# Graph attention layer: the mask of equal destinations on ScalarE, and index tables moved in 96 rows

### What is the reference?

```python
h = relu(layernorm(x))
q = h @ Wq + bq; k = h @ Wk + bk; v = h @ Wv + bv        # (nodes, 8 heads, 32)
e = edge_attr @ We
k_j = k[src] + e; v_j = v[src] + e; q_i = q[dst]
alpha = sum(q_i * k_j, -1) / sqrt(32)
ex = exp(alpha - segment_max(alpha, dst)[dst])
alpha = ex / segment_sum(ex, dst)[dst]
out = segment_sum(v_j * alpha, dst) + h @ Ws + bs
return x + out
```

### What was edited?

The mask was one VectorE instruction, a comparison of the destination row with the destination of each partition. It becomes two ScalarE activations: the absolute distance |row - own|, then relu(1 - distance). Destinations are kept multiplied by 2^110, so the distance of different ones is far above 1. The negated destinations are a new small table made by VectorE in step 2. ScalarE makes the mask after the key copy of the step and before the eviction of the second pair of nodes; TensorE waits for it by its own semaphore.

The raw index loads of 97 rows (SyncE's queue) and 1 row (ScalarE's queue) become 96 rows and two single rows; the table writes of 98 rows become 96 and 2. The three bias rows are loaded and split ahead of the weights instead of behind them, and the biases that are spread over all partitions get a semaphore of their own and are combined after the first statistics.

In the diff `segments` with `+` stands in ScalarE's program, the one with `-` stood in VectorE's.

```diff
-        FIRST = (TILES - 1) * P
+        EVEN = TILES // 16 * 16
+        FIRST = EVEN * P
...
             for raw, given, at in RAW:
-                sp.dma_start(raw[0:TILES - 1, :], given[at:at + FIRST].rearrange("(t p) -> t p", p=P))\
+                sp.dma_start(raw[0:EVEN, :], given[at:at + FIRST].rearrange("(t p) -> t p", p=P))\
                     .then_inc(s_raw, 16)
             load_x(0)
-            sp.wait_ge(s_raw, 96)
+            sp.wait_ge(s_raw, 144)
...
-                sp.dma_start(table.rearrange("(t p) -> t p", p=P), raw).then_inc(s_tables, 16)
+                at = table.rearrange("(t p) -> t p", p=P)
+                sp.dma_start(at[0:EVEN, :], raw[0:EVEN, :]).then_inc(s_tables, 16)
+                sp.dma_start(at[EVEN:TILES, :], raw[EVEN:TILES, :]).then_inc(s_tables, 16)
...
             for raw, given, at in RAW:
+                act.dma_start(raw[EVEN:EVEN + 1, :],
+                              given[at + FIRST:at + FIRST + P].rearrange("(t p) -> t p", t=1)).then_inc(s_raw, 16)
                 act.dma_start(raw[TILES - 1:TILES, 0:LAST_EDGES - at],
-                              given[at + FIRST:E].rearrange("(t p) -> t p", t=1)).then_inc(s_raw, 16)
-            act.wait_ge(s_raw, 96)
+                              given[at + FIRST + P:E].rearrange("(t p) -> t p", t=1)).then_inc(s_raw, 16)
+            for k, given in enumerate((bq, bk, bs)):
+                act.dma_start(bias_row[:, k * D:(k + 1) * D], given.rearrange("(a b) -> a b", a=1))\
+                    .then_inc(s_bias_in, 16)
+            act.wait_ge(s_raw, 144)
...
-            for k, given in enumerate((bq, bk, bs)):
-                act.dma_start(bias_row[:, k * D:(k + 1) * D], given.rearrange("(a b) -> a b", a=1))\
-                    .then_inc(s_bias_in, 16)
-            act.dma_start(bias_vk[:, :], bv[:].partition_broadcast(P)).then_inc(s_bias_in, 16)
-            act.dma_start(bias_k_all, bk[:].partition_broadcast(P)).then_inc(s_bias_in, 16)
+            act.dma_start(bias_vk[:, :], bv[:].partition_broadcast(P)).then_inc(s_bias_all, 16)
+            act.dma_start(bias_k_all, bk[:].partition_broadcast(P)).then_inc(s_bias_all, 16)
...
+            def segments(m):
+
+                act.wait_ge(s_row[m % RR], 16 * (m // RR + 1))
+                wait(act, s_sums, m - 1)
+                act.activation(apart[m % 2][:, :], dst_row[m % RR][:, :], ACT.Abs, bias=less_dst[:, m:m + 1])\
+                    .then_inc(s_apart, 1)
+                act.wait_ge(s_apart, m + 1)
+                act.activation(same[m % 2][:, :], apart[m % 2][:, :], ACT.Relu, scale=-1.0, bias=1.0)\
+                    .then_inc(s_same, 1)
...
                 keys(n)
+                for m in weighed_in(n):
+                    segments(m)
                 if b >= 0 and n % GT == 0:
                     turned_scores(b)
...
             shares(GROUPS - 1)
+            for m in range(WEIGHED, TILES):
+                segments(m)
...
+                dve.tensor_scalar(less_dst[:, :], dst_col[:, 1:TILES + 1], -1.0, None, ALU.mult).then_inc(s_less_dst, 1)
...
-            def segments(m):
-
-                dve.wait_ge(s_row[m % RR], 16 * (m // RR + 1))
-                dve.tensor_tensor(same[m % 2][:, :], dst_row[m % RR][:, :],
-                                  dst_col[:, m + 1:m + 2].to_broadcast([P, P]), ALU.is_equal).then_inc(s_same, 1)
...
             def step(n):
                 b = n // GT - 1
                 ahead = n + AHEAD - 1
-                for m in weighed_in(n):
-                    segments(m)
                 low_of_eT(n)
...
+            dve.wait_ge(s_bias_in, 48)
+            dve.tensor_copy(bias_high, bias_row[:, :]).then_inc(s_bias_cut, 1)
+            dve.wait_ge(s_bias_cut, 2)
+            dve.tensor_tensor(bias_low, bias_row[:, :], bias_high.bitcast(F32), ALU.subtract).then_inc(s_bias_cut, 1)
...
             shifts(1)
+            dve.wait_ge(s_bias_all, 32)
+            dve.tensor_tensor(bias_vk[:, :], bias_vk[:, :], bias_k_all, ALU.subtract).then_inc(s_bias_vk, 1)
...
             for m in range(WEIGHED, TILES):
-                segments(m)
                 weigh(m)
...
             def segment_sums(m):
                 pe.wait_ge(s_weighted, m + 1)
+                pe.wait_ge(s_same, m + 1)
```

More of the change, by code:

```diff
@@ L188, in build @@
         weighted = [sb(f"weighted{u}", [P, D]) for u in range(2)]
+        less_dst = sb("less_dst", [P, TILES])
+        apart = [sb(f"apart{u}", [P, P]) for u in range(2)]
         same = [sb(f"same{u}", [P, P]) for u in range(2)]
@@ L267, in build @@
         s_bias_in = sem("bias_row_loaded")
+        s_bias_all = sem("bias_on_all_rows_loaded")
         s_bias_cut = sem("bias_parts_ready")
@@ L329, in build @@
         s_same = sem("same_ready")
+        s_apart = sem("distance_ready")
+        s_less_dst = sem("less_dst_ready")
         s_alphaT = sem("alpha_transposed")
@@ L384, in build @@
         out_rest = out[FULL * GROUP:N, :].rearrange("(p j) d -> p j d", j=RJ)
-        FIRST = (TILES - 1) * P
+        EVEN = TILES // 16 * 16
+        FIRST = EVEN * P
+        assert TILES - EVEN == 2
         RAW = ((raw_dst, dst, 0), (raw_next, dst, 1), (raw_src, src, 0))
@@ L426, in _ @@
             load_x(1)
-            sp.wait_ge(s_tables, 80)
+            sp.wait_ge(s_tables, 128)
             sp.wait_ge(s_flag, 1)
@@ L688, in step @@
                     edge_hT(n + 1)
+            act.wait_ge(s_bias_zero, 2)
+            act.wait_ge(s_bias_cut, 3)
+            act.dma_start(bias2[1:2, :].bitcast(F32), bias_low.bitcast(F32)).then_inc(s_bias2, 16)
             act.wait_ge(s_weights, 16 * 5)
@@ L694, in _ @@
                 act.activation(high[:, :, :], given, ACT.Copy).then_inc(s_w_high, 1)
-            act.wait_ge(s_bias_zero, 2)
-            act.wait_ge(s_bias_cut, 3)
-            act.dma_start(bias2[1:2, :].bitcast(F32), bias_low.bitcast(F32)).then_inc(s_bias2, 16)
             act.wait_ge(s_w_low, 3)
@@ L718, in _ @@
             dve.memset(ones2[0:2, :].bitcast(F32), 1.0).then_inc(s_bias_cut, 1)
-            dve.wait_ge(s_raw, 96)
+            dve.wait_ge(s_raw, 144)
             dve.tensor_scalar(table_f[:, 0, :], raw_dst[:, :], APART, None, ALU.mult).then_inc(s_scaled, 1)
@@ L1012, in _ @@
                     .then_inc(s_w_low, 1)
[L1013 to L1017, removed]
             edge_statistics(0)
```

### Where does the old version spend its time?

How to read it: one execution, slowest core, us unless ns; L and a number is a source line. 1 busy time by engine, 2 the same in 40 slices (tenths; PEclk the granted TensorE clock), 3 DMA queues, 4 the chain that set the end, 5 groups by cost and what they waited for, 6 DMA issues and landing times.

```text
span 892.4 us, 17483 instructions
## 1 busy us (share of the span) xinstructions
PE 836.8 (94%) x6321; PEld 789.0 (88%) x6321; DVE 792.3 (89%) x1839; ACT 542.6 (61%) x1166; POOL 602.5 (68%) x508
## 2 busy tenths in 40 slices
PE   0599999999999999999999999999999999999971
PEld 0589999999999999999999999999999999999950
DVE  2798989999999999999999998998999999989872
ACT  1466766666666666666666666666676666666610
POOL 3555557776776776776776777777777777777454
PEclk9999999999999999999999999999999999999975
DMA  5355566665666676667667667677677676676553
GB/s 156 123 185 175 166 193 176 181 199 174 199 190 185 197 206 176 197 197 190 194 200 191 191 190 206 188 196 201 189 202 191 192 193 197 198 186 190 135 97 39
DMA packets 74262, 161.33 MB, mean 181 GB/s; under 512 B 13997, under 2 KB 39712, under 8 KB 74176
## 3 DMA queue, kind: packets, MB, share of 16 engines
q1 hardware_dynamic: 44132, 109.74, 38.5%
q0 software_dynamic: 28352, 48.89, 24.1%
q10 hardware_dynamic: 1692, 1.58, 0.6%
HBM read 98.29 MB, written 64.30 MB: 182 GB/s over the span
## 4 chain that ended last, share of the span: by engine, by line
PE 90%; DVE 4%; DMA 2%; issue 1%; POOL 1%; ACT 1%; SPq 0%; DVEq 0%; POOLq 0%
PE ps_y L1154 20%; PE ps_kv L1169 10%; PE ps_y L1159 10%; PE ps_hT L1142 10%; PE ps_y L1161 5%; PE ps_kv L1191 5%; PE ps_kv L1174 5%; PE ps_q L1169 5%; PE ps_sums L1200 5%; PE ps_hT_edge L1114 5%; PE ps_q L1174 3%; PE ps_kv L1194 3%; PE ps_e L1132 2%; PE ps_q L1179 1%; PE ps_kv L1183 1%
## 5 line engine op out<-in xcount | busy, mean ns | idle before, releaser
L515 POOL DMA_INDIRECT x_edge<-in_x,tile_rows x196 | 205.0, 1046 | 183.9 <-PE ps_e L1132 125.4
L639 ACT ACTIVATE normed<-x_in,shift,rstd 128x256 f32<-128x256 f32 x391 | 221.6, 592 | 0.0
L1154 PE MATMUL ps_y<-w_qs_high,hT_high 128*128 128x256 f32 (+1 forms) x782 | 218.7, 302 | 0.0
L1154 PE MATMUL ps_y<-w_qs_low,hT_high 128*128 128x256 f32 (+1 forms) x782 | 202.5, 281 | 0.0
L529 POOL DMA_INDIRECT out_rows<-final,tile_rows x98 | 160.2, 1635 | 34.8 <-issue 20.5
L860 DVE TENSOR_TENSOR hT_low<-ps_hT,hT_high 128x512 fp32r<-128x512 f32 x196 | 133.6, 682 | 32.4 <-ACT hT_high L659 30.7
L1159 PE MATMUL ps_y<-w_qs_high,hT_low 128*128 128x256 f32 (+1 forms) x782 | 155.5, 280 | 0.0
L507 POOL TENSOR_TENSOR rstd<-var_eps,minus_half 128x6 f32<-128x6 f32 x98 | 133.0, 1357 | 28.7 <-DVE var_eps L882 23.8
L1154 PEld LDWEIGHTS ps_y<-w_qs_high,hT_high 128*128 128x128 f32 (+1 forms) x782 | 147.9, 189 | 0.0
L1154 PEld LDWEIGHTS ps_y<-w_qs_low,hT_high 128*128 128x128 f32 (+1 forms) x782 | 147.9, 189 | 0.0
L897 DVE TENSOR_TENSOR x_in<-ps_y,x_in 128x512 f32<-128x512 f32 x196 | 133.1, 679 | 15.4 <-PE ps_y L1161 15.1
(11 more groups left out here) (157 smaller groups left out, 1773.6 us busy)
## 6 DMA issues: line engine op xcount, KB each, us to landing
x_in<-in_x SPq DMA_DIRECT2D x97, 512.0 KB, 6.1
out_rows<-x_in SPq DMA_DIRECT2D x97, 512.0 KB
dst_row<-dst_table SPq DMA_DIRECT2D x98, 64.0 KB, 5.1
x_edge<-in_x,tile_rows POOLq DMA_INDIRECT x196, 5.5
e_in<-in_edge_attr,tile_rows POOLq DMA_INDIRECT x98, 4.9
out_rows<-final,tile_rows POOLq DMA_INDIRECT x98
final<-dst_table SPq DMA_DIRECT2D x7, 56.0 KB
x_in<-in_x SPq DMA_DIRECT2D x1, 336.0 KB, 6.3
```

The source lines that it names most:

```text
L515: pool.indirect_dma_start(out=to, out_offset=None, in_=table[:, :], in_offset=bass.IndirectOffsetOnAxis(ap=tile_rows[:, n, k:k + 1], axis= ...
L639: done = act.activation(normed[0:p, j, :], x_in[n % XR][0:p, j, :], ACT.Relu, scale=rstd[r][0:p, 2 + j:3 + j], bias=shift[r][0:p, 2 + j:3 ...
L1154: pe.matmul(at, hT[pair][:, k, c, 0:p], w_qs[part][:, c, D:2 * D], start=c == 0 and part == 0, stop=False)
```

### What were the times without the change?

| what | value |
|---|---|
| median of 3 runs | 894.1 us (893.13 to 894.35) |
| the profiled execution | 894.23 us, its span 892.4 us |
| TensorE matmul (PE) | 836.8 us busy, 94% |
| VectorE (DVE) | 792.3 us, 89% |
| ScalarE (ACT) | 542.6 us, 61% |
| GpSimd (POOL) | 602.5 us, 68% |
| granted TensorE clock | 0.982 of full, mean |
| DMA | 161.33 MB, 181 GB/s mean |
| chain that ended last | PE 90%, DVE 4%, DMA 2% |

### Did it help?

New time over old: 0.9967, so close to no change.

The kernel takes 891.08 us (median of 8 runs, 890.33 to 892.57) against 894.18 us (8 runs, 893.13 to 895.5) of the kernel before: ratio 0.9967, 95% interval 0.9956 to 0.9977. The profiled execution took 891.16 us, with a span of 889.4 us against 892.4.

A forecast was written before the change was run, and what follows sets the result against it. The prediction took TensorE to bound the steady loop, 99.91 of 100 us busy. Its sum was 894.1 - 4.3 (start) + 0.2 (new table) - 0.8 (tail) = 889.2 us, with 0 from the loop; range 886.5 to 892.5.

The forecast's parts named there:

- main cause: At the start: three 97-row loads, 149 KB, run on one DMA engine at 22 GB/s and need about 6.8 us.
- tail's term: In the tail: four VectorE masks of 0.20 us leave TensorE's chain, as ScalarE makes them ahead; 0.8 us less.
- start's term: At the start: raw indices near 5.5 us instead of 10.67, all following about 5 us earlier, 4.3 us kept after contention.
- small table of negated destinations: In an early step that VectorE limits: making the new table adds 0.2 us.
- loop's term: In the steady loop: TensorE is the bound, so moving the mask off VectorE gives 0 us.
- feared way to the other side: Loop: later x load and eviction cost TensorE 0.1 us in most of 87 steps; near 900 us; slower given 0.06.
- x load: In the loop: leaves about 3.4 us later behind the mask, lands near 414.3 after 6.1 us, just before the statistics.

### Why the time fell by 3.1 us and not by 4.9

The forecast was 889.2 us; the kernel took 891.08, inside the range of 886.5 to 892.5. The direction and the main cause were right; the tail's term of the sum had the wrong sign.

**The main cause: three loads of 97 rows ran on one DMA engine.** The forecast read this from the start of the trace: with nothing else running, the DMA share was 0.07 of 16 engines at 22 GB/s, and 149 KB need 6.8 us at that rate, all of it ahead of every gather and weight. That was right, and it is why the kernel got faster. In 96 rows the indices were used at 6.03 us instead of 10.67, and with that edit alone, masks and biases left as they were, the kernel took 890.59 us against 894.98 on the same chip (ratio 0.9946, 0.9931 to 0.9961). With 94 rows they came at 7.68 us, between the two, and the DMA share while they ran alone was 0.14 to 0.15 at 43 to 45 GB/s, twice that of 97 rows. The Trainium skill, "DMA: Bandwidth & Descriptors", section "Why a DMA increments its semaphore by 16 and not by 1", says that a copy is split over the largest number of engines, up to 16, that divides the outer dimension of both its source and its destination. By that rule 97 rows get 1 engine, 94 get 2 and 96 get 16; the order of the three measured arrivals and the doubled rate with 94 rows agree.

**The start's term (-4.3 us) was nearly right; it came to -3.9.** The forecast expected about 5 us earlier and some of it back by DMA contention. Of 4.64 us, 4.59 us reached the first low-part product in the profiled execution, so contention took almost nothing there; with the raw loads alone it was 3.83 of 4.47, as a gather landed later. In the full change what was given back came from TensorE: between that product and the transposes for step 1 the lead fell from 4.59 to 3.99 us, because more of the first step ran at half rate (four weight products of edge attributes took 0.81 us of the chain instead of 0.47, two low-part products 0.85 instead of 0.69, a bias product 0.21 instead of 0.12; together 0.59 us). The small table of negated destinations cost VectorE 0.12 us where it limits, not 0.2.

**The loop's term (0 us) was right.** From the first product of step 4 to the weighted sums of step 96 both kernels need the same: 779.33 us before, 779.28 after. With the mask alone on ScalarE it was 779.15, with two tail masks made early 779.63; with only the raw loads changed, masks on VectorE, 779.81. No kernel of the study differs by more than 0.7 us over 92 steps, and the two sorts overlap. VectorE lost one instruction a step, but TensorE was busy 99.91 of 100 us already. The feared way to the other side did not happen either: the mask held ScalarE for 0.64 us between key copy and eviction, and TensorE did not wait for that eviction in the loop. The x load left 3.4 us later, as forecast, but landed faster (median of 4.1 us from issue in the loop instead of 6.1), so VectorE's statistics never waited for it. That it landed faster because it no longer goes out right behind the store of 512 KB is likely, but was not tested.

**The tail's term (-0.8 us) is the step that failed: it came to about +1.0.** The forecast took the 0.20 us of VectorE for each of four tail masks off the chain, assuming that ScalarE would make them ahead. It did not look at where ScalarE's program has them: behind the wait for the last group's softmax shares. So ScalarE stood idle while VectorE worked on the softmax, and then made the first mask, two passes, when TensorE already needed it; TensorE waited 1.12 us. The last step of the loop lost another 0.38 us (the lead fell from 3.98 to 3.60), since it makes two masks ahead of its last eviction. Later masks did leave the chain and gave 0.4 us back. The mask on ScalarE alone, loads as before, showed the same wait of 1.12 us and the same stretch of 5.99 us ahead of the tail's first sum, against 5.00 before. Its time hardly shows it (895.22 us against 894.98, ratio 1.0, 0.9991 to 1.0009), since five of its ten executions had a higher mean granted clock than any of the 15 of the kernel before on that chip; at the same mean clock, 0.981 to 0.982, it took 895.72 us against 894.96. With the first two tail masks moved into ScalarE's idle time, the stretch was 4.81 us and the kernel took 890.03 us, ratio 0.9944 (0.9931 to 0.9958) against 0.9967 (0.9956 to 0.9977) of the full change.

In the two profiled executions the start with the new table gave -3.9 us where -4.1 was forecast, the loop -0.05 where 0 was, and the last step and the tail +1.0 where -0.8 was. So 1.8 of the 1.9 us that the forecast missed are the tail's. That the stretches add up so closely is in part luck, since the start differs between executions by up to about 1 us, as said below. The index loads earned the gain, and in these traces the mask's move, which most of the edit is about, took about 1 us of it back.

What stays open: how much of the gain the earlier biases and the tables in 96 rows have. The full change was 1.0 us further ahead at step 4 than the kernel with the raw loads alone (65.45 against 66.47 us), but that is one execution each, and the start differs by as much between executions of kernels with the same loads: with the mask alone on ScalarE step 4 began at 70.41 us against 69.38 before, and with two tail masks made early at 64.81 against 65.45. Open is also why executions with the mask on ScalarE more often had the higher mean clock.

### What carries over to other kernels?

Look at the DMA share where a transfer runs alone: a share near 1/16, here 0.07, points to one engine, and then the row count of the load is worth more than its bytes; split it so that the large part has a row count that 16 divides, as 96 rows here. Work taken from an engine that was not the bound was worth nothing in this loop, though it was done in every step, so its value must be sought in start and tail, stage by stage. When work moves to another engine, ask not only whether that engine has room but behind which wait its program puts the work, above all in the tail, where the loop's slack is gone.

### What did the runs show beside?

- The third load of 97 rows took the queue 2.58 us to issue (2.30 to 4.88), and the x load behind it another 2.25 us. In 96 rows the same two took 0.43 us each, in 94 rows 0.35 and 1.18. So the loads with the fewest engines also went with the longest issues on that queue; why was not tested.
- At the start TensorE runs at half rate, though the granted clock reads 1.00 in these stretches: the weight products of 512 columns follow each other at 0.43 us, later at 0.23, the rates of 1.2 and 2.4 GHz. By the starts of neighbouring matmuls the rate rose at about 37.9 us before, 34.7 in the full change and 36.1 with the raw loads alone, though with those alone TensorE had started no later than in the full change (26.01 against 26.21 us). At half rate a matmul takes twice as long, so by our estimate each us more of it costs about 0.5 us. That is as large as the effects of the tail, so executions of such kernels are to be compared stretch by stretch.

SyncE's queue and the two matmul rates in the timeline of the kernel before, at the start:

```profile
2.30 2.58 SPq L413 DMA_DIRECT2D v_ring<-in_src  x1
4.92 2.25 SPq L398 DMA_DIRECT2D x_in<-in_x  x1
...
36.10 0.63 PE L1169 MATMUL ps_kv<-w_kv_low,hT_edge_high 128*128 128x512 f32 x1
36.52 0.63 PE L1169 MATMUL ps_kv<-w_kv_high,hT_edge_high 128*128 128x512 f32 x1
36.95 0.63 PE L1169 MATMUL ps_kv<-w_kv_low,hT_edge_high 128*128 128x512 f32 x1
...
38.22 0.28 PE L1191 MATMUL ps_kv<-w_e_high,eT_high 128*128 128x256 f32 x1
38.34 0.28 PE L1191 MATMUL ps_kv<-w_e_low,eT_high 128*128 128x256 f32 x1
```

The 512-column products start 0.43 us apart; the 256-column ones behind them 0.12 us apart, where half of 0.43 would be 0.21.
